# Residual adds on VectorE, filling products all through the group norm, and a new order up to the batch norm

### Which function is being tuned?

```
x = x + deform(_gn(x), conv_W, conv_b)         # x: (16, 16, 16, 32) = image, row, column, channel
t = x as (16, 256, 32) tokens
n = _ln_t(t);  t = t + softmax(n n^T / sqrt(32)) n
n = _ln_t(t);  wx = batchnorm(n W^T) * gamma + beta
               y_k = sigmoid(wx_k + y_{k-1} V^T)   # 256 steps over the tokens
t = t + y

def _gn(v):       # one channel per group: mean and variance over the 256 pixels of an image
def deform(x, W, b):
    offsets = conv3x3(x, W, 'SAME') + b            # 2 offsets per channel and pixel
    coords = clip(offsets + grid, 0, 15)
    return bilinear sample of each channel's own image at coords
```

### What does the change do?

`add_residual`, the sum of attention and residual into `t2`, moves from GpSimd's list to VectorE's, behind `scale_attention` of the same quad. TensorE's products on zeros, 22 ahead of the first means and 6 behind them, become 19 ahead and 16 spread between the steps of the group norm. VectorE's grid points move behind both centrings, and `columns(0)` moves ahead of `means(1)` and of `variances(0)`. All four lists are in another order up to the batch norm; the calls themselves are the same. In the diff the middle of each list, where only the order of calls within the sampling slots differs, is cut.

```diff
@@ -426,18 +426,11 @@
                 msk = mask2[:, :].unsqueeze(1).unsqueeze(3).broadcast_to([P, QB, 2, HH])
                 pool.tensor_tensor(xb[:, slot, :, :, :], src, msk, ALU.mult).then_inc(xb_done, 1)
 
-            def add_residual(q):
-                pool.wait_ge(attn_scaled, q + 1)
-                by_step = (t[:, q, :].rearrange("p (c s) -> p s c", s=CHUNK) for t in (attn, t1))
-                pool.tensor_tensor(t2[:, :, q, :], *by_step, ALU.add).then_inc(t_done[1], 1)
-
             pool.wait_ge(hatmid_made, 2)
             scaled_pixels(0)
             scaled_pixels(1)
             for slot in range(0, 16):
                 diagonal_images(slot)
-            for q in range(QUADS):
-                add_residual(q)
             pool.wait_ge(bn_eps, 1)
             pool.tensor_tensor(brstd[:, :], bve[:, :], neg_half[:, :], ALU.pow).then_inc(bn_rstd, 1)
 
@@ -519,30 +512,30 @@
                 act.activation(ex[q][:, 2 * i:2 * i + 2, :, :].rearrange("p b h t -> p (b h t)"), pair[i][:, :],
                                ACT.Exp, scale=float(C) ** -0.5).then_inc(exp_done, 1)
 
-            sort_weights()
             group_squares(0)
             group_squares(1)
             group_inverse(0)
+            sort_weights()
             group_inverse(1)
             copy_columns(0)
             copy_columns(1)
             high_halves(0)
+            copy_images(0)
             copy_weights()
             distances(0, 1)
-            copy_images(0)
-            copy_images(1)
             distances(0, 0)
             distances(1, 1)
-            distances(1, 0)
+            copy_images(1)
             distances(2, 1)
...
             exponentials(1, 1)
+            squares(0, 3)
+            root(0, 3)
             exponentials(2, 0)
-            squares(0, 3)
             exponentials(2, 1)
-            root(0, 3)
             squares(1, 0)
+            copy_tokens(3)
             exponentials(3, 0)
             exponentials(3, 1)
-            copy_tokens(3)
@@ -858,130 +851,144 @@
                 pe.matmul(projected(q).rearrange("p (s c) -> p s c", s=CHUNK), wv_t[:, 0, :], n2s[:, :, q, :],
                           start=True, stop=True).then_inc(wx_ready, 1)
 
-            keep_clock(WARM)
+            keep_clock(WARM - 4)
+            keep_clock(1)
             means(0)
-            keep_clock(3)
+            keep_clock(1)
+            keep_clock(1)
+            keep_clock(1)
+            keep_clock(1)
+            keep_clock(1)
+            keep_clock(1)
+            keep_clock(1)
+            columns(0)
             means(1)
             keep_clock(1)
-            keep_clock(2)
+            keep_clock(1)
+            keep_clock(1)
+            keep_clock(1)
             variances(0)
-            columns(0)
+            keep_clock(1)
+            keep_clock(1)
+            keep_clock(1)
+            keep_clock(1)
+            keep_clock(1)
             columns(1)
-            variances(1)
             token_columns(0)
             token_columns(1)
+            variances(1)
             convolve(0, 0)
             convolve(0, 1)
             convolve(0, 2)
             convolve(1, 0)
             turn_weights()
             convolve(1, 1)
+            images(0)
             convolve(1, 2)
             spread_coords(0, 1)
-            images(0)
+            spread_coords(0, 0)
             images(1)
             spread_coords(1, 1)
-            spread_coords(0, 0)
             inner_sums(0)
-            convolve(2, 0)
             spread_coords(1, 0)
             spread_coords(2, 1)
+            convolve(2, 0)
+            convolve(2, 1)
+            inner_sums(1)
+            spread_coords(3, 1)
+            spread_coords(2, 0)
+            convolve(2, 2)
             outer_sums(0)
-            inner_sums(1)
-            spread_coords(2, 0)
-            spread_coords(3, 1)
-            convolve(2, 1)
-            inner_sums(2)
+            outer_sums(1)
             spread_coords(4, 1)
             spread_coords(3, 0)
-            convolve(2, 2)
-            outer_sums(1)
-            outer_sums(2)
...
             row_sums(0)
+            centre(0, 3)
+            attend(0)
+            variance(0, 3)
             scores(2, 0)
             scores(2, 1)
-            centre(0, 3)
             row_sums(1)
-            variance(0, 3)
-            attend(0)
-            row_sums(2)
             attend(1)
+            tokens(3)
             centre(1, 0)
             scores(3, 0)
             scores(3, 1)
+            row_sums(2)
+            attend(2)
             variance(1, 0)
-            tokens(3)
-            attend(2)
+            centre(1, 1)
             row_sums(3)
             attend(3)
-            centre(1, 1)
+            variance(1, 1)
             centre(1, 2)
-            variance(1, 1)
             variance(1, 2)
             centre(1, 3)
             variance(1, 3)
@@ -1224,107 +1231,116 @@
                 dve.wait_ge(attn_ready, q + 1)
                 dve.tensor_tensor(attn[:, q, :], G[0][:, 0:T], rden[:, q, :], ALU.mult).then_inc(attn_scaled, 1)
 
+            def add_residual(q):
+                dve.wait_ge(attn_scaled, q + 1)
+                by_step = (t[:, q, :].rearrange("p (c s) -> p s c", s=CHUNK) for t in (attn, t1))
+                dve.tensor_tensor(t2[:, :, q, :], *by_step, ALU.add).then_inc(t_done[1], 1)
+
             def statistics(f):
                 dve.wait_ge(wx_ready, 2 * f + 2)
                 dve.bn_stats(bst[:, f, :], S[:, f * 512:(f + 1) * 512]).then_inc(wx_stats, 1)
 
             group_sums(0)
-            grid_points()
-            centring()
-            groups_of_partitions()
             group_centre(0)
             group_sums(1)
             group_square_sums(0)
             group_centre(1)
+            grid_points()
             group_square_sums(1)
             group_root(0)
             normalise_columns(0)
             double_spread()
-            turn_sums()
+            group_root(1)
+            centring()
             normalise_columns(1)
-            group_root(1)
+            normalise_columns(2)
+            normalise_columns(3)
             coordinates(0)
             clip_coordinates(0)
-            normalise_columns(2)
             low_halves(0)
             coordinates(1)
-            normalise_columns(3)
             clip_coordinates(1)
             negative_hats(0)
+            negative_hats(1)
+            turn_sums()
             products(0, 0)
             products(0, 1)
-            negative_hats(1)
             products(1, 0)
+            low_halves(1)
             products(1, 1)
             negative_hats(2)
-            low_halves(1)
             negative_hats(3)
+            coordinates(2)
+            clip_coordinates(2)
             products(2, 0)
             products(2, 1)
-            coordinates(2)
-            clip_coordinates(2)
+            products(3, 0)
             negative_hats(4)
...
             add_samples(3)
+            split_tokens(2)
             reciprocals(0)
-            reciprocals(1)
             scale_attention(0)
+            add_residual(0)
             normalise(0, 3, n1[:, 3, :])
             split_tokens(3)
+            reciprocals(1)
+            scale_attention(1)
+            add_residual(1)
             reciprocals(2)
-            scale_attention(1)
             scale_attention(2)
+            add_residual(2)
             reciprocals(3)
             scale_attention(3)
+            add_residual(3)
             normalise(1, 0, n2s[:, :, 0, :])
             normalise(1, 1, n2s[:, :, 1, :])
             normalise(1, 2, n2s[:, :, 2, :])
```

More of the change, by code:

```diff
@@ L529, in _ @@
             high_halves(0)
+            copy_images(0)
             copy_weights()
             distances(0, 1)
-            copy_images(0)
-            copy_images(1)
             distances(0, 0)
             distances(1, 1)
-            distances(1, 0)
+            copy_images(1)
             distances(2, 1)
             high_halves(1)
+            distances(1, 0)
+            distances(3, 1)
             distances(2, 0)
-            distances(3, 1)
             distances(4, 1)
             distances(3, 0)
+            high_halves(2)
+            distances(5, 1)
             distances(4, 0)
-            distances(5, 1)
-            high_halves(2)
             distances(6, 1)
@@ L552, in _ @@
             squares(0, 0)
-            high_halves(3)
             distances(9, 1)
@@ L556, in _ @@
             root(0, 0)
+            distances(9, 0)
             distances(10, 1)
-            distances(9, 0)
+            copy_tokens(0)
+            high_halves(3)
             distances(11, 1)
             distances(10, 0)
+            squares(0, 1)
             distances(12, 1)
-            copy_tokens(0)
             distances(11, 0)
-            squares(0, 1)
-            distances(13, 1)
             root(0, 1)
             distances(12, 0)
+            distances(13, 1)
+            distances(13, 0)
+            copy_tokens(1)
             distances(14, 1)
```

(143 more changed lines are left out.)

### Where does the old version spend its time?

One profiled execution on the slowest core, in us unless ns is written; L12 is line 12 of the kernel. 1 busy time (PEld: TensorE's weight loads), 2 busy tenths in 40 slices (PEclk: granted clock), 3 DMA queues, 4 the chain that ended last, 5 costly groups with the idle time before them and its releaser, 6 DMA issues.

```text
span 122.1 us, 3246 instructions
## 1 busy us (share of the span) xinstructions
PE 106.1 (87%) x1314; PEld 57.6 (47%) x1314; DVE 88.1 (72%) x186; ACT 74.6 (61%) x124; POOL 22.7 (19%) x51
## 2 busy tenths in 40 slices
PE   5990599999999999999999999998999769788850
PEld 2330398456344343443444445543565439566630
DVE  6334968383689579878969898575958897786663
ACT  4001235058896588599999877977185890666630
POOL 7884012307930000000000000000334300000000
PEclk9999559999999999999999999999999999999998
DMA  0447200000000000000000000000000000000033
GB/s 9 115 125 111 39 4 0 0 0 8 3 5 0 0 5 0 5 0 8 0 5 0 5 0 5 0 0 0 5 0 0 5 0 3 0 0 0 0 86 86
DMA packets 8182, 1.95 MB, mean 16 GB/s; under 512 B 7912, under 2 KB 7912, under 8 KB 8168
## 3 DMA queue, kind: packets, MB, share of 16 engines
q1 hardware_dynamic: 7640, 1.63, 6.6%
q10 hardware_dynamic: 528, 0.13, 0.5%
HBM read 1.23 MB, written 0.52 MB: 14 GB/s over the span
## 4 chain that ended last, share of the span: by engine, by line
PE 62%; DVE 15%; issue 9%; DMA 5%; SPq 3%; ACT 3%; POOL 1%; POOLq 0%; DVEq 0%
PE inner_bank L753 14%; PE sum_norm_banks L705 9%; PE pair_banks L715 8%; PE sum_norm_banks L770 7%; PE pair_banks L1020 6%; DMA cb<-in_L_conv_b_dram 5%; DVE rden L1220 4%; PE pair_banks L815 3%; DVE prod L1185 3%; PE pair_banks L671 3%; PE inner_bank L829 2%; ACT ys L604 2%; PE sum_norm_banks L791 2%; PE sum_norm_banks L795 2%; SPq L343 1%
## 5 line engine op out<-in xcount | busy, mean ns | idle before, releaser
L494 ACT ACTIVATE hats<-pair_banks,hat_mid 128x1024 f32<-128x1024 f32 x32 | 34.2, 1111 | 7.5 <-PE pair_banks L715 7.4
L1185 DVE SCALAR_TENSOR_TENSOR prod<-hats,inner_bank 128x512 f32<-128x512 f32 x32 | 20.7, 684 | 6.7 <-PE inner_bank L753 4.4
L753 PE MATMUL inner_bank<-hats,xb 32*32 32x256 f32 x512 | 17.5, 380 | 0.7 <-DVE prod L1185 0.4
L432 POOL TENSOR_TENSOR t<-attn,t 128x256 f32<-128x256 f32 x4 | 4.6, 1161 | 56.5 <-DVE attn L1225 56.5
L1177 DVE TENSOR_SCALAR hats<-hats 128x1024 f32<-128x1024 f32 x16 | 11.2, 703 | 2.6 <-ACT hats L494 2.5
L753 PEld LDWEIGHTS inner_bank<-hats,xb 32*32 32x32 f32 x512 | 8.0, 104 | 9.2 <-DVE prod L1185 5.1
L705 PE MATMUL sum_norm_banks<-xc,conv_wt 128*128 128x512 f32 x24 | 12.2, 619 | 0.0
L715 PE MATMUL pair_banks<-low,spread 32*128 32x256 f16 (+1 forms) x96 | 10.1, 303 | 0.0
L636 PE MATMUL inner_bank<-warm 128*128 128x512 f16 x28 | 9.0, 485 | 1.3 <-DVE warm L1063 1.3
L715 PE MATMUL pair_banks<-high,spread 32*128 32x256 f16 (+1 forms) x96 | 10.0, 310 | 0.0
L770 PE MATMUL sum_norm_banks<-prod,sum 128*32 128x256 f32 x128 | 9.8, 390 | 0.0
(11 more groups left out here) (175 smaller groups left out, 177.5 us busy)
## 6 DMA issues: line engine op xcount, KB each, us to landing
xr<-in_x_dram SPq DMA_DIRECT2D x2, 256.0 KB
xt<-in_x_dram SPq DMA_DIRECT2D x8, 64.0 KB, 2.5
out_dram<-result SPq DMA_DIRECT2D x3, 128.0 KB, 2.1
wc<-in_L_conv_W_dram SPq DMA_DIRECT2D x2, 72.0 KB, 5.3
out_dram<-result ACTq DMA_DIRECT2D x1, 128.0 KB, 2.6
cb<-in_L_conv_b_dram SPq DMA_DIRECT2D x4, 0.1 KB, 2.6
w_nat<-in_L_ffn_W_dram SPq DMA_DIRECT2D x4, 4.0 KB, 1.7
v_nat<-in_L_ffn_V_dram SPq DMA_DIRECT2D x4, 4.0 KB, 1.6
```

What stands on the lines that cost most here:

```text
L494: act.activation(hats[:, slot % HBUF, k, :, :, :].rearrange("p h b m -> p (h b m)"), pair[1 - k][:, :], ACT.Abs, bias=hat_mid[:, 0:1]).the ...
L753: ins = pe.matmul(G[i][outs, :].rearrange("p (h b m) -> p h b m", h=2, b=2)[:, :, half, :], xb[rows, slot, j, :, :].rearrange("p c r -> p ...
L1185: dve.scalar_tensor_tensor(out=prod[:, slot % 2, i].rearrange("p h b m -> p h (b m)"), in0=hats[:, slot % HBUF, 0, :, 2 * i:2 * i + 2, :]. ...
```

### How long did it take before?

| | us |
|---|---|
| median of 3 runs (123.18 to 124.78) | 123.34 |
| the profiled execution, its own time | 124.26 |
| its span in the trace | 122.1 |
| busy in the span: TensorE / VectorE / ScalarE / GpSimd | 106.1 / 88.1 / 74.6 / 22.7 |
| longest idle time of TensorE before 20 us, until 13.6 us | 4.6 |
| chain of waits: TensorE / VectorE / DMA | 62% / 15% / 5% |

### Faster or slower?

Faster: a run takes 4.4% less time than it did.

| | before | after |
|---|---|---|
| median us | 123.38 (123.18 to 124.78, 4 runs) | 118.2 (118.09 to 118.27, 4 runs) |
| ratio after / before, 95% interval | | 0.9556 (0.9486 to 0.9627) |
| span of the profiled execution | 122.1 | 115.8 |
| TensorE / VectorE / ScalarE / GpSimd busy | 106.1 / 88.1 / 74.6 / 22.7 | 104.8 / 90.1 / 74.1 / 18.3 |
| granted clock, mean | 0.968 | 0.988 |

The kernel is faster by 5.2 us; a sum of 3.4 was forecast.

A forecast was written before the change was run, and what follows sets the result against it. TensorE was taken to bound the middle, with the change acting mostly elsewhere. Start, middle and end summed as 123.3 - 2.6 - 0.1 - 0.7 = 119.9 us, range 118.5 to 121.7.

The forecast's parts named there:

- the three terms: Savings forecast for the kernel's start, middle and end: 2.6, 0.1 and 0.7 us.
- the main cause: Start: VectorE stands behind grid points waiting for the bias, 5.68 us of the chain; they move behind both centrings.
- The start: Up to the first coordinates: second centring ends about 12.5, first coordinates start near 20.6 instead of 23.20, saving 2.6 us.
- The clock: Group norm: without filling products TensorE's clock would fall again; with them it was assumed to stay at full.
- The middle: Sampling slots: same TensorE work reordered hands the gain on; 0.1 us more for an earlier image product, within 0.7 either way.
- The end: Last residual add on VectorE, about 0.42 us against GpSimd's 1.16: last sum 0.7 us earlier; reciprocals' order neither adds nor takes.
- The way to the other side: Middle: TensorE waits for VectorE's products in most of 16 slots, 0.3 us each, 4.8 in all: 124.7 us.

The follow-up runs named there:

- the whole new start: Kernel before with all calls up to the first convolution and first coordinates as in the kernel after, sampling slots, attention and GpSimd adds as before: 120.17 us, ratio 0.9676.
- the new slots and the old end: Kernel after with calls from the first row sums to the second layer norm in the order of before, adds on GpSimd: 118.87 us.

### Why was the prediction wrong?

It forecast 119.9 us, in a range from 118.5 to 121.7; 118.2 were measured. The direction and the main cause were right, and two of the three terms were too small.

**The main cause.** VectorE's list had the grid points ahead of the first centring, and they wait for a bias transfer that holds the chain of waits for 5.68 us; ScalarE's list had its sorting of the convolution weights ahead of the squares, and that waited for a transfer until 10.12 us. With the grid points moved behind both centrings and the sorting behind the first group root, and nothing else changed, the kernel took 120.49 us against 123.95 on the same chip: 3.5 us. The clock still fell to 0.50 there. How the 3.5 us divide between the two moves was not tried. With the whole new start, filling products included, it took 120.17: 3.8 us.

**The start was put at 2.6 us; it brought 3.8** (3.2 against the 123.38 of the main measurement). Two steps were too long. The first: "the filling products and the first transposes at full clock (about 1.7 us instead of 3.2)". The 3.2 us were 16 transposes, both halves of the images; one half is eight, and holds TensorE for 0.87 us. The first transposes ended at 10.98 us and not at 11.4, the second centring at 12.13 and not at 12.5. The second step is the larger: "Square sums, roots and four column scalings of 0.7 then end near 20.6". That leaves 8.1 us from the second centring to the first coordinates, nearly as long as it was before (15.03 to 23.20). But before, TensorE ran that stretch at half clock until 18.6 us, with all 16 transposes in it. In the kernel after it has eight transposes there, at full clock, 0.87 us in place of 3.20, and the stretch took 7.0 us, 1.19 of filling products included. Both steps together put the first coordinates at 20.6; they came at 19.12.

**The clock.** That it would fall without the filling products and stay up with them was assumed. With them it stayed at 1.00 through the group norm. Without them three runs of the kernel after took 117.91, 117.96 and 118.61 us, the first two at a mean clock of 1.000, the third with a fall to 0.50 in the group norm. With them the kernel takes 118.2. So the products are a cost of 0.2 to 0.3 us that takes away a risk, and not the source of the gain. With the start's order changed alone, TensorE idled from 9 to 10.7 us and its clock was 0.50 from 12 us; in the kernel after that stretch was filled and the clock stayed at 1.00. The Trainium skill, "TensorE: Matmul & The Clock Gate", section "What's actually happening", puts it as "the default state is throttled, and activity releases the throttle"; these two traces agree.

**The middle was put at 0.1 us; it brought 1.3.** The step that failed: "the same TensorE work in another order, nearly without gaps before, so it should hand the gain on". With the new slots and the old end the kernel took 118.87 us; with the old slots and the old end 120.17. "Nearly without gaps" was read from busy time, and that does not say how long a piece of work holds the engine. From the second inner sums to the first reciprocal TensorE was busy for 47.47 us with the old slots and 46.22 with the new, and idle for 0.64 and 0.63. So the 1.3 us came out of busy time, and 1.0 of it out of the two groups of products that spread coordinates, 12.77 us in all before and 11.79 after. They use different rows: four of them alone hold the chain for 0.54 us, an adjacent pair of twelve for 0.56. Where they stand apart, or the second has to wait, they are paid one after the other (0.98 us for one such pair), and no idle time shows it. The Trainium skill, same page, section "Part 3: Packing small matmuls — row/col tiling", says that products on different tiles of the array run at the same time; the trace agrees with the pair of 0.56 us. The other 0.3 us of busy time are not explained.

The order also has to fit the other lists. Joining the groups in the old slots made the kernel 6.7 us slower, because the moved group waited up to 1.9 us for ScalarE. Turning the order within 12 pairs of the kernel after cost 1.45 us, 1.3 of it in idle time of TensorE (1.92 us against 0.66), with the spreading no longer than before. So a poor fit alone can cost as much as the new slots gained.

**The end was put at 0.7 us; it brought 0.7** (118.2 against 118.87 with the old end), and that agreement is luck. By the marks in the traces, from the first reciprocal to the scale of the batch norm, the end gained 1.0 us, and about 0.3 was lost outside the traced span, where kernels that add on VectorE spend 2.4 to 2.5 us and the others 2.0 to 2.2. Two steps were wrong. One add took 0.63 to 0.67 us on VectorE, not the 0.42 estimated from the multiply of the same size. With the adds back on GpSimd, at 1.16 each, TensorE's last centring product waited for the last of them, and the stretch took 0.6 us more. The medians, 118.48 and 118.2, differ by 0.3, which is no more than the runs spread. The other 0.4 us is the order of the reciprocals, which I said would add nothing. With the old order VectorE stood idle for 1.27 and 1.34 us ahead of a reciprocal and a scaling; with the new order and the adds on GpSimd for 0.82 and 0.82 ahead of two reciprocals; with the adds on VectorE not at all. The Trainium skill, "GPSIMD Engine Reference", section "3.1 Elementwise — side-by-side cycle accounting", has GpSimd 1.96 times slower on an add of 2048 elements; here, on 256, it is 1.16 to 0.65, 1.8 times.

**The way to the other side**, TensorE waiting for VectorE's products in the new slots, did not come: the stretch from 28.5 to 75 us has 0.66 us of idle time.

### What carries over to other kernels?

Look first for a call that waits for a late transfer and stands ahead of work that does not need it: moving such calls in two lists brought 3.5 us here. Work on different rows of TensorE is worth placing next to each other, but a group moved ahead takes its waits with it and stops all that stands behind; move the work that it waits for as well. Before a row's duration goes into a sum, count which calls it holds (16 transposes were two steps, not one), and ask at which clock it ran.

### What did the runs show of the hardware that was not expected?

- The same idle stretch of TensorE lowered its clock in some runs and not in others. Without filling products the kernel took 117.91 and 117.96 us at a mean clock of 1.000 and 118.61 at 0.977; with them four runs lay within 118.09 to 118.27.
- A half clock of over 3 us in the group norm (0.50 from 12 to past 15 us, with the start's order changed alone) went with first coordinates only 0.5 us later than in the kernel after. There the 16 transposes hold the chain for 3.51 us; in the kernel after they hold it for 1.74, but the filling products between the steps hold it for 3.56 (1.51, 0.86 and 1.19). Only a part of these 3.56 us is lost: without filling products TensorE stood idle for 2.0 us (0.78, 0.79 and 0.45) between the same steps.
- The time outside the traced span was 2.4 to 2.5 us in all 13 runs of the three kernels that add on VectorE, and 2.0 to 2.2 us in all others. The cause is open.
- The add into `t2`, which takes both operands with a step of four elements, took 0.63 to 0.67 us on VectorE; the multiply of the same 128 x 256 elements ahead of it, with both operands in order, took 0.42. What of its form makes the difference was not tried.
